# An attention and mixture-of-experts kernel: small VectorE operations moved to PSUM operands

## The chip, the cores and the metric

The kernel runs on the eight cores of one Trainium2 chip, one sequence of the batch on each core, with no traffic between cores. The metric is the device time of the slowest core in microseconds. Median before the change: 140.53 us of 3 runs (140.41 to 140.74).

In all rows PE is TensorE's matmul, PEld its weight load, DVE VectorE, ACT ScalarE, POOL GpSimd, SP the engine that issues the DMAs.

## The reference, cut to what matters

For each of 8 sequences (256 tokens, 128 channels), in float32:

```
x = x + attention(layernorm(x), ctx, ctx, mask)        # 16 heads of 8, with biases
h = layernorm(x)
logits  = h @ router_w                                 # 4 experts
weights = softmax of the two largest logits, 0 for the other two experts
for e in 4 experts:                                    # hidden width 2730 each
    hidden     = silu(h @ gate_w[e] + gate_b[e]) * (h @ up_w[e] + up_b[e])
    expert_out = hidden @ down_w[e] + down_b[e]
    mixed     += weights[:, e] * expert_out
x = x + mixed
```

All experts are computed for all tokens. The routing weights are only multiplied in at the end of each expert.

## The kernel before, in words

The first 37 us of the span are the attention; the change touches nothing of it. What follows is one stream of 44 steps, 11 for each expert (`PAIRS`), on data with channels in the partitions and 256 tokens in the free dimension. A step m takes one pair of hidden chunks of 128 units. The 11th step of each expert (m = 10, 21, 32, 43; called the tail step here) has one whole chunk and the 42 units that are left over.

Each float32 value is split in a high part (fp32r) and a low part, so that one product takes three matmuls: high by high, low by high, high by low. In step m PE issues, by `gate_and_up(m)`: 6 matmuls into `gate_bank[m % 2]`, then 6 into `up_bank[m % 3]` (a tail step has 6 and 3: its gate bank's second half holds the 42 gate units in rows 0 to 41 and the 42 up units from row 64 on). Then by `down(m - 3)` (`LAG` = 3) 6 matmuls into `down_bank[e % 2]`, or 5 for a tail step.

The order of every engine is written out by hand, one queue for each, with semaphores between them:

- ACT in step m: `silu(m)` (L394, two halves, from the gate bank to `gact`), `hidden_high(m - 1)` (L410; for a tail step L405 and L407), `weights_high(m + 3)` (L416).
- DVE in step m: `top_two(m)` (routing, only at m = 0, 3, 4, 5, 6, 9), `hidden(m)` (L664, two halves: (up + bias) times gact, in place in the up bank), `hidden_low(m - 1)` (L681; for a tail step L674 and L677, the last one raising `s_hlo`), and once for each expert `mix(e - 1)` (L690, L696), at m = 19, 25, 36 and after the last step.
- POOL: `low(m)` (L281), the low part of the weights, from `wraw` and `whi`, both in SBUF. Between two of them, once, `second` (L298).
- SP: a load of the step's weights each, in a ring of 6.

The waits of PE at the head of a step are

```python
need(pe, s_silu, m - 1)
if pair == 1:
    need(pe, s_h, m - 1)
```

before the gate products and `need(pe, s_hlo, m - UP_RING + 1)` before the up products. `need(engine, sem, v)` waits until `sem` is at least v, and does nothing for v of 0 or less. `s_h` is raised by `hidden`, `s_hlo` by `hidden_low`, each once a step. pair == 1 are the steps 1, 12, 23 and 34, two after a tail step, whose gate bank is the tail step's.

`top_two` finds the rank of each expert for each token by comparisons of all pairs of the logits, on 128x8 to 128x32 elements, in some 19 DVE instructions with semaphores between those that depend on each other. All its tiles are in SBUF, but for the logits that L610 reads from PSUM. PE waits for its last result, `mixw`, at m = 11 (`transpose_shares`), and the shares go through DRAM to `mixb`, spread over the partitions.

Of the kernel before, what the change touches and what calls it, by code (L numbers as in the profile page):

```python
# [53 lines left out]
def program(nc, x, ctxT, mask, wts, wo_heads, bv, bo, consts, wpair, wlast, biases, dbT, router, shares, out):  # L54
    ctx = ExitStack()
    with ctx:
# [44 lines left out]
        mixed = sb("mixed", [P, S])  # L101
        rw, rsplit = sb("rw", [P, E]), sb("rsplit", [P, 2, E], F32R)
        lg = sb("lg", [P, QT, E])
        cge, cgt = sb("cge", [P, QT, E, E]), sb("cgt", [P, QT, E, E])
        rank, wexp = sb("rank", [P, QT, E]), sb("wexp", [P, QT, E])
        ltop, wsum = sb("ltop", [P, QT]), sb("wsum", [P, QT])
# [11 lines left out]
        tailh = sb("tailh", [P, S])  # L118
# [15 lines left out]
        logit_bank = misc  # L134
        gate_bank, up_bank, down_bank, mix_bank = [bank[0], bank[1]], [bank[2], bank[3], bank[6]], [bank[4], bank[5]], misc
# [99 lines left out]
        def _(pool):  # L235
# [68 lines left out]
        def _(act):  # L304
# [132 lines left out]
        def _(dve):  # L437
# [155 lines left out]
            other = lg[:, :, :].unsqueeze(2).to_broadcast([P, QT, E, E])  # L593
# [4 lines left out]
            def top_two(m):  # L598

# [7 lines left out]
                elif m == 3:  # L607
                    dve.wait_ge(s_rt, 1)
                    logits = logit_bank[:, 0:QT * 2 * E].rearrange("p (t h e) -> p t e h", h=2, e=E)
                    dve.tensor_reduce(lg[:, :, :], logits, AX.X, ALU.add).then_inc(s_top2, 1)  # L610
                elif m == 4:
                    dve.wait_ge(s_top2, 1)
                    dve.tensor_tensor(cge[:, :, :, :], other, own, ALU.is_ge).then_inc(s_top2, 1)
                    dve.tensor_tensor(cgt[:, :, :, :], other, own, ALU.is_gt).then_inc(s_top2, 1)
                    dve.tensor_reduce(ltop[:, :], lg[:, :, :], AX.X, ALU.max).then_inc(s_top2, 1)
                elif m == 5:
                    dve.wait_ge(s_top2, 4)
                    dve.tensor_tensor(cge[:, :, :, :], cge[:, :, :, :], before, ALU.mult).then_inc(s_top2, 1)
                    dve.tensor_tensor(cgt[:, :, :, :], cgt[:, :, :, :], after, ALU.mult).then_inc(s_top2, 1)
                    dve.wait_ge(s_top2, 6)  # L620
                    dve.tensor_tensor(cge[:, :, :, :], cge[:, :, :, :], cgt[:, :, :, :], ALU.add).then_inc(s_top2, 1)
                    dve.wait_ge(s_top2, 7)
                    dve.tensor_reduce(rank[:, :, :], cge[:, :, :, :], AX.X, ALU.add).then_inc(s_top2, 1)
                elif m == 6:
                    dve.wait_ge(s_top2, 8)
                    dve.scalar_tensor_tensor(out=lg[:, :, :], in0=rank[:, :, :], scalar=1.5, in1=lg[:, :, :],
                                             op0=ALU.is_lt, op1=ALU.mult).then_inc(s_top2, 1)
                    dve.wait_ge(s_top2, 9)
                    dve.tensor_reduce(wsum[:, :], lg[:, :, :], AX.X, ALU.add).then_inc(s_top2, 1)
                    dve.wait_ge(s_top2, 10)  # L630

                    dve.scalar_tensor_tensor(out=share[:, :], in0=ltop[:, :], scalar=-2.0, in1=wsum[:, :],
                                             op0=ALU.mult, op1=ALU.add).then_inc(s_top2, 1)
                elif m == 9:
                    dve.wait_ge(s_rexp, 1)
                    dve.scalar_tensor_tensor(out=wexp[:, :, :], in0=rank[:, :, :], scalar=0.5,
                                             in1=second[:, :].unsqueeze(2).to_broadcast([P, QT, E]),
                                             op0=ALU.is_lt, op1=ALU.max).then_inc(s_top2, 1)
                    dve.tensor_scalar(wsum[:, :], second[:, :], 1.0, None, ALU.add).then_inc(s_top2, 1)
                    dve.wait_ge(s_top2, 13)  # L640
                    dve.reciprocal(share[:, :], wsum[:, :]).then_inc(s_top2, 1)
                    dve.scalar_tensor_tensor(out=rank[:, :, :], in0=rank[:, :, :], scalar=1.5, in1=wexp[:, :, :],
                                             op0=ALU.is_lt, op1=ALU.mult).then_inc(s_top2, 1)
# [25 lines left out]
            def hidden_low(m):  # L669
                e, pair = expert_of(m)  # L670
                need(dve, s_down, m - HID_RING + 1)
                if pair == PAIRS - 1:
# [4 lines left out]
                    dve.tensor_tensor(htail[e % 2][UP0:UP0 + TAIL, :], tailh[0:TAIL, :],  # L677
# [6 lines left out]
            def mix(e):  # L684

                dve.wait_ge(s_down, PAIRS * (e + 1))
                dve.wait_ge(s_mixb, 16)
                need(dve, s_add, e)
                by_tile = lambda v: v.rearrange("p (t n) -> p t n", t=QT)
                dve.scalar_tensor_tensor(out=by_tile(mixed[:, :]), in0=by_tile(down_bank[e % 2][:, 0:S]),  # L690
                                         scalar=db_sb[:, e:e + 1], in1=mixb[:, :, e, :],
                                         op0=ALU.add, op1=ALU.mult).then_inc(s_mix, 1)
                dve.wait_ge(s_mix, e + 1)
                if e == 0:
                    dve.wait_ge(s_acc0, QT)
                dve.tensor_tensor(acc[:, :], acc[:, :], mixed[:, :], ALU.add).then_inc(s_add, 1)  # L696
# [14 lines left out]
        def _(pe):  # L711
# [177 lines left out]
            def transpose_shares():  # L889
                pe.wait_ge(s_top2, 16)  # L890
# [9 lines left out]
            def down(m):  # L900
# [3 lines left out]
                if pair == 0:  # L904
                    need(pe, s_mix, e - 1)
# [24 lines left out]
            def gate_and_up(m):  # L930
# [6 lines left out]
                if pair == 1:  # L937
                    need(pe, s_h, m - 1)
# [103 lines left out]
```

## Time and profile before

| | us |
|---|---|
| median of 3 runs | 140.53 |
| span of the slowest core (core 3) in the profiled execution | 138.8 |
| spans of the eight cores | 136.8 to 138.8 |
| PE busy | 127.7 (92%) |
| ACT busy | 115.3 (83%) |
| DVE busy | 108.0 (78%) |
| POOL busy | 99.6 (72%) |
| DMA, 16 engines | 48.6% |

No time of its own is recorded for the profiled execution; the median is 1.7 us above its span. Busy times are from start to end of instructions that overlap on PE, so that 92% is not how near PE is to its peak; the starts of the matmuls tell more. A line number names the code that issues an instruction.

### The profile page before, as it was taken

What the parts mean: (1) busy time and instruction counts of PE and PEld (TensorE: products, weight loads), DVE (VectorE), ACT (ScalarE), POOL (GpSimd) and SP (SyncE); (2) the same over time, 40 slices, a digit from 0 to 9 for tenths busy, and PEclk for the clock granted to TensorE, in tenths of its full rate; (3) what the DMA queues carried; (4) which work ended last, traced back from release to release, by engine and by line L of the source; (5) the groups of instructions that cost most, each with busy time, mean ns of one, the idle gap of its engine ahead of it and who ended that gap; (6) DMA issues with size and microseconds to landing.
All of it is one profiled execution on the core that took longest, in us unless ns stands there. A gap on an engine that the chain in (4) does not pass through costs nothing.

```text
span 138.8 us, 3209 instructions; the slowest of 8 cores (136.8 to 138.8 us)
## 1 busy us (share of the span) xinstructions
PE 127.7 (92%) x1095; PEld 119.4 (86%) x1095; DVE 108.0 (78%) x284; ACT 115.3 (83%) x250; POOL 99.6 (72%) x74
## 2 busy tenths in 40 slices
PE   7399599999799999958999999999999999999990
PEld 5277488887499989958999999999999999999980
DVE  1369999995637999999566869978976877997782
ACT  4358999986389989939699999999999999999550
POOL 3436699992238988965788897899797899889200
PEclk9999999999999999996899999999999999999999
DMA  4839930433003567573479766757656767300001
GB/s 57 186 58 279 314 150 0 112 115 120 0 5 113 116 213 194 161 211 116 115 159 316 209 165 200 214 142 197 187 171 205 196 166 214 101 0 0 5 0 38
DMA packets 8800, 19.14 MB, mean 138 GB/s; under 512 B 1224, under 2 KB 3024, under 8 KB 8784
## 3 DMA queue, kind: packets, MB, share of 16 engines
q1 hardware_dynamic: 8784, 18.94, 48.6%
q8 instruction: 9, 0.15, 0.5%
q14 instruction: 7, 0.06, 0.1%
HBM read 18.80 MB, written 0.14 MB: 136 GB/s over the span
## 4 chain that ended last, share of the span: by engine, by line
PE 70%; DVE 13%; ACT 7%; issue 3%; DMA 3%; POOL 1%; SPq 0%; DVEq 0%; ACTq 0%
PE bank L895 12%; PE bank L896 12%; PE bank L898 12%; PE bank L922 6%; PE bank L916 6%; PE bank L915 6%; PE bank L776 5%; PE bank L792 3%; ACT gact L394 3%; DMA w<-in_wts 3%; PE bank L764 2%; DVE hlo L681 2%; DVE bank L664 2%; PE bank L714 2%; ACT whi L416 2%
## 5 line engine op out<-in xcount | busy, mean ns | idle before, releaser
L281 POOL TENSOR_TENSOR wlo<-wraw,whi 128x768 fp32r<-128x768 f32 (+1 forms) x44 | 80.9, 1840 | 17.0 <-ACT whi L416 15.8
L895 PE MATMUL bank<-xhi,whi 128*128 128x256 f32 x172 | 49.5, 288 | 2.4 <-DVE hlo L681 2.0
L664 DVE SCALAR_TENSOR_TENSOR bank<-bank,wbias,gact 128x256 f32<-128x256 f32 x84 | 37.2, 487 | 17.9 <-ACT gact L394 16.4
L896 PE MATMUL bank<-xhi,wlo 128*128 128x256 f32 x172 | 48.9, 284 | 0.0
L898 PE MATMUL bank<-xlo,whi 128*128 128x256 f32 x172 | 48.6, 283 | 0.0
L394 ACT ACTIVATE gact<-bank,wbias 128x256 f32<-128x256 f32 x88 | 37.1, 479 | 5.4 <-PE bank L898 4.4
L895 PEld LDWEIGHTS bank<-xhi,whi 128*128 128x128 f32 x172 | 33.0, 192 | 3.2 <-DVE hlo L681 2.4
L416 ACT ACTIVATE whi<-wraw 128x768 fp32r<-128x768 f32 (+1 forms) x41 | 34.7, 847 | 0.0
L898 PEld LDWEIGHTS bank<-xlo,whi 128*128 128x128 f32 x172 | 33.0, 192 | 0.0
L896 PEld LDWEIGHTS bank<-xhi,wlo 128*128 128x128 f32 x172 | 32.9, 191 | 0.0
L681 DVE TENSOR_TENSOR hlo<-bank,hhi 128x512 fp32r<-128x512 f32 x40 | 27.3, 683 | 0.2
L410 ACT ACTIVATE hhi<-bank 128x512 fp32r<-128x512 f32 x40 | 24.2, 604 | 3.2 <-DVE bank L664 2.6
L915 PE MATMUL bank<-hhi,whi 128*128 128x256 f32 x84 | 22.3, 286 | 0.0
L916 PE MATMUL bank<-hhi,wlo 128*128 128x256 f32 x84 | 22.3, 285 | 0.0
L922 PE MATMUL bank<-hlo,whi 128*128 128x256 f32 x84 | 17.5, 287 | 0.1
L916 PEld LDWEIGHTS bank<-hhi,wlo 128*128 128x128 f32 x84 | 16.2, 193 | 0.0
L915 PEld LDWEIGHTS bank<-hhi,whi 128*128 128x128 f32 x84 | 16.2, 193 | 0.0
L922 PEld LDWEIGHTS bank<-hlo,whi 128*128 128x128 f32 x84 | 13.4, 194 | 0.3 <-DVE hlo L681 0.3
L339 ACT ACTIVATE prob<-bank,negtop 128x256 f32<-128x256 f32 x32 | 13.3, 502 | 0.0
L516 DVE CUSTOM_DVE_ANT_0 bank<-bank,maskb 128x256 f32<-128x256 f32 x32 | 12.7, 453 | 0.0
L193 POOL TENSOR_TENSOR qhead<-qkpack,cst 128x512 fp32r<-128x512 f32 x7 | 7.1, 1043 | 4.8 <-DVE qkpack L461 4.8
L776 PE MATMUL bank<-cst,prob 128*128 128x128 f32 x64 | 9.5, 274 | 0.0
(121 smaller groups left out, 142.5 us busy)
## 6 DMA issues: line engine op xcount, KB each, us to landing
wraw<-in_wpair SPq DMA_DIRECT2D x40, 384.0 KB, 4.0
wraw<-in_wlast SPq DMA_DIRECT2D x4, 320.0 KB, 3.6
mixb<-shares SPq DMA_DIRECT2D x1, 512.0 KB, 4.8
mask_sb<-in_mask SPq DMA_DIRECT2D x2, 128.0 KB, 3.8
x<-in_x SPq DMA_DIRECT2D x1, 128.0 KB, 2.3
w<-in_wts SPq DMA_DIRECT2D x1, 128.0 KB, 4.2
ctx_sb<-in_ctxT SPq DMA_DIRECT2D x1, 128.0 KB, 4.1
w<-in_wts SPq DMA_DIRECT2D x2, 64.0 KB, 5.8
```

Source lines behind the costliest of these rows:

```text
L281: pool.tensor_tensor(lo[:, 0:w], raw[:, 0:w], hi[:, 0:w].bitcast(F32), ALU.subtract).then_inc(s_w, 1)
L394: ins = act.activation(gact[m % 2][0:rows, c * S:(c + 1) * S], gate_bank[m % 2][0:rows, c * S:(c + 1) * S], ACT.Silu, bias=wbias[0:rows, e ...
L410: act.activation(hhi[m % HID_RING][:, :], up_bank[m % UP_RING][:, :], ACT.Copy).then_inc(s_hhi, 1)
L416: act.activation(whi[m % SPLIT_RING][:, 0:w], wraw[m % RAW_RING][:, 0:w], ACT.Copy).then_inc(s_wha, 1)
L664: ins = dve.scalar_tensor_tensor(out=dst, in0=src, scalar=bias, in1=gate, op0=ALU.add, op1=ALU.mult)
L681: dve.tensor_tensor(hlo[m % HID_RING][:, :], up_bank[m % UP_RING][:, :], hhi[m % HID_RING][:, :].bitcast(F32), ALU.subtract).then_inc(s_hl ...
L895: pe.matmul(dst, hi, xhi[:, :], start=True, stop=False)
L896: pe.matmul(dst, lo, xhi[:, :], start=False, stop=False)
L898: return pe.matmul(dst, hi, xlo[:, :], start=False, stop=True)
L915: pe.matmul(dst, hi[:, at[c]], high[c], start=(pair, c) == (0, 0), stop=False)
L916: pe.matmul(dst, lo[:, at[c]], high[c], start=False, stop=False)
L922: ins = pe.matmul(dst, hi[:, at[c]], low[c], start=False, stop=False)
```

## The change

It gives DVE instructions that had all operands in SBUF at least one operand or the output in PSUM.

- Routing: bank 7 (`misc`), columns 64 to 191, holds the logits' copy, the comparisons, the copy of the rank and the weights. The logits and the rank are now made twice, once in SBUF and once in PSUM, by two more reductions. Counts on `s_top2` go from 16 to 18.
- Tail step: the 42 rows of the product are written to rows 0 to 41 of the second half of the tail step's gate bank, not to `tailh` in SBUF. ACT (L407) and DVE (L677) read them there. So this bank is free only when `hidden_low` of the tail step is through, and the wait of PE at pair == 1 is on `s_hlo` in place of `s_h`.
- Mix: the expert's sum is scaled in place in `down_bank`, and then added to `acc`, in place of going through `mixed` in SBUF. PE's wait before the first down product of an expert is on `s_add` in place of `s_mix`.

```diff
+        lg_ps, cge_ps, cgt_ps = routing(64, QT, E), routing(96, QT, E, E), routing(128, QT, E, E)
+        rank_ps, chosen_ps, wexp_ps = routing(160, QT, E), routing(168, QT, E), routing(176, QT, E)
+        wsum_ps, both_ps = routing(184, QT), routing(188, QT)
...
-                    act.activation(htail[e % 2][0:TAIL, :], tailh[0:TAIL, :], ACT.Copy).then_inc(s_hhi, 1)
+                    act.activation(htail[e % 2][0:TAIL, :], gate_bank[m % 2][0:TAIL, S:2 * S], ACT.Copy).then_inc(s_hhi, 1)
...
-            other = lg[:, :, :].unsqueeze(2).to_broadcast([P, QT, E, E])
+            other = lg_ps.unsqueeze(2).to_broadcast([P, QT, E, E])
...
                     dve.tensor_reduce(lg[:, :, :], logits, AX.X, ALU.add).then_inc(s_top2, 1)
+                    dve.tensor_reduce(lg_ps, logits, AX.X, ALU.add).then_inc(s_top2, 1)
                 elif m == 4:
-                    dve.wait_ge(s_top2, 1)
-                    dve.tensor_tensor(cge[:, :, :, :], other, own, ALU.is_ge).then_inc(s_top2, 1)
-                    dve.tensor_tensor(cgt[:, :, :, :], other, own, ALU.is_gt).then_inc(s_top2, 1)
+                    dve.wait_ge(s_top2, 2)
+                    dve.tensor_tensor(cge_ps, other, own, ALU.is_ge).then_inc(s_top2, 1)
+                    dve.tensor_tensor(cgt_ps, other, own, ALU.is_gt).then_inc(s_top2, 1)
                     dve.tensor_reduce(ltop[:, :], lg[:, :, :], AX.X, ALU.max).then_inc(s_top2, 1)
                 elif m == 5:
...
+                    dve.tensor_tensor(cge[:, :, :, :], cge_ps, before, ALU.mult).then_inc(s_top2, 1)
+                    dve.tensor_tensor(cgt_ps, cgt_ps, after, ALU.mult).then_inc(s_top2, 1)
                     dve.wait_ge(s_top2, 7)
+                    dve.tensor_tensor(cge[:, :, :, :], cgt_ps, cge[:, :, :, :], ALU.add).then_inc(s_top2, 1)
+                    dve.wait_ge(s_top2, 8)
                     dve.tensor_reduce(rank[:, :, :], cge[:, :, :, :], AX.X, ALU.add).then_inc(s_top2, 1)
+                    dve.tensor_reduce(rank_ps, cge[:, :, :, :], AX.X, ALU.add).then_inc(s_top2, 1)
                 elif m == 6:
...
+                    dve.scalar_tensor_tensor(out=chosen_ps, in0=rank_ps, scalar=1.5, in1=lg[:, :, :],
                                              op0=ALU.is_lt, op1=ALU.mult).then_inc(s_top2, 1)
...
+                    dve.tensor_reduce(both_ps, chosen_ps, AX.X, ALU.add).then_inc(s_top2, 1)
+                    dve.wait_ge(s_top2, 12)
+                    dve.scalar_tensor_tensor(out=share[:, :], in0=ltop[:, :], scalar=-2.0, in1=both_ps,
                                              op0=ALU.mult, op1=ALU.add).then_inc(s_top2, 1)
                 elif m == 9:
                     dve.wait_ge(s_rexp, 1)
-                    dve.scalar_tensor_tensor(out=wexp[:, :, :], in0=rank[:, :, :], scalar=0.5,
+                    dve.scalar_tensor_tensor(out=wexp_ps, in0=rank_ps, scalar=0.5,
                                              in1=second[:, :].unsqueeze(2).to_broadcast([P, QT, E]),
                                              op0=ALU.is_lt, op1=ALU.max).then_inc(s_top2, 1)
...
+                    dve.tensor_scalar(wsum_ps, second[:, :], 1.0, None, ALU.add).then_inc(s_top2, 1)
+                    dve.wait_ge(s_top2, 15)
+                    dve.reciprocal(share[:, :], wsum_ps).then_inc(s_top2, 1)
+                    dve.scalar_tensor_tensor(out=chosen_ps, in0=rank[:, :, :], scalar=1.5, in1=wexp_ps,
                                              op0=ALU.is_lt, op1=ALU.mult).then_inc(s_top2, 1)
-                    dve.wait_ge(s_top2, 15)
-                    dve.tensor_tensor(mixw[:, :, :], rank[:, :, :], share[:, :].unsqueeze(2).to_broadcast([P, QT, E]),
+                    dve.wait_ge(s_top2, 17)
+                    dve.tensor_tensor(mixw[:, :, :], chosen_ps, share[:, :].unsqueeze(2).to_broadcast([P, QT, E]),
                                       ALU.mult).then_inc(s_top2, 1)
...
                     if (pair, c) == (PAIRS - 1, 1):
-                        need(dve, s_hlo, PAIRS * e)
-                        dst, src = tailh[0:TAIL, :], gate_bank[m % 2][UP0:UP0 + TAIL, S:2 * S]
+                        dst, src = gate_bank[m % 2][0:TAIL, S:2 * S], gate_bank[m % 2][UP0:UP0 + TAIL, S:2 * S]
...
-                    dve.tensor_tensor(htail[e % 2][UP0:UP0 + TAIL, :], tailh[0:TAIL, :],
+                    dve.tensor_tensor(htail[e % 2][UP0:UP0 + TAIL, :], gate_bank[m % 2][0:TAIL, S:2 * S],
                                       htail[e % 2][0:TAIL, :].bitcast(F32), ALU.subtract).then_inc(s_hlo, 1)
...
-                by_tile = lambda v: v.rearrange("p (t n) -> p t n", t=QT)
-                dve.scalar_tensor_tensor(out=by_tile(mixed[:, :]), in0=by_tile(down_bank[e % 2][:, 0:S]),
-                                         scalar=db_sb[:, e:e + 1], in1=mixb[:, :, e, :],
+                summed = down_bank[e % 2][:, 0:S]
+                by_tile = summed.rearrange("p (t n) -> p t n", t=QT)
+                dve.scalar_tensor_tensor(out=by_tile, in0=by_tile, scalar=db_sb[:, e:e + 1], in1=mixb[:, :, e, :],
                                          op0=ALU.add, op1=ALU.mult).then_inc(s_mix, 1)
...
-                dve.tensor_tensor(acc[:, :], acc[:, :], mixed[:, :], ALU.add).then_inc(s_add, 1)
+                dve.tensor_tensor(acc[:, :], summed, acc[:, :], ALU.add).then_inc(s_add, 1)
...
                 if pair == 0:
-                    need(pe, s_mix, e - 1)
+                    need(pe, s_add, e - 1)
...
                 if pair == 1:
-                    need(pe, s_h, m - 1)
+                    need(pe, s_hlo, m - 1)
```

## Rows read from the trace of the kernel before

**Rows 1.** Page of the profile, span in 40 slices: granted TensorE clock, tenths
```profile
PEclk9999999999999999996899999999999999999999
```

**Rows 2.** Stretches of core 3: busy by engine (instructions), clock, DMA share, GB/s
```profile
64.00:65.00 1.00, 1.00 (x7) 1.00 (x7) 0.98 (x3) 1.00 (x5) 1.00 (x1) 0.50 0.09 34
...
110.00:120.00 10.00, 10.00 (x87) 10.00 (x86) 7.90 (x18) 9.90 (x22) 9.28 (x6) 1.00 0.66 189
```

**Rows 3.** Timeline of PE, core 3: start, duration, engine, line, operation, [idle before]
```profile
49.09 0.28 PE L895 MATMUL bank<-xhi,whi 128*128 128x256 f32 x1
...
56.24 0.28 PE L895 MATMUL bank<-xhi,whi 128*128 128x256 f32 x1
...
60.74 0.28 PE L898 MATMUL bank<-xlo,whi 128*128 128x256 f32 x1
...
62.87 0.39 PE L895 MATMUL bank<-xhi,whi 128*128 128x256 f32 x1 [1.85 <-DVE hlo L681]
...
133.93 0.28 PE L916 MATMUL bank<-hhi,wlo 128*128 128x256 f32 x1
```

**Rows 4.** Timeline of DVE, core 3, around the stall of 62.87
```profile
57.60 1.68 DVE L636 SCALAR_TENSOR_TENSOR wexp<-rank,second 128x8 f32<-128x8 f32 x1
...
61.34 0.88 DVE L664 SCALAR_TENSOR_TENSOR bank<-bank,wbias,gact 128x256 f32<-128x256 f32 x2
...
62.13 0.68 DVE L681 TENSOR_TENSOR hlo<-bank,hhi 128x512 fp32r<-128x512 f32 x1
```

**Rows 5.** Groups by line and form: busy us, mean ns | idle before, releaser
```profile
L281 POOL TENSOR_TENSOR wlo<-wraw,whi 128x768 fp32r<-128x768 f32 x40 | 74.6, 1866 | 16.5 <-ACT whi L416 15.3
...
L696 DVE TENSOR_TENSOR acc<-acc,mixed 128x256 f32<-128x256 f32 x4 | 4.7, 1179 | 0.1
...
L642 DVE SCALAR_TENSOR_TENSOR rank<-rank,wexp 128x8 f32<-128x8 f32 x1 | 1.7, 1737 | 0.0
...
L613 DVE TENSOR_TENSOR cge<-lg 128x32 f32<-128x32 f32 x1 | 1.7, 1714 | 0.0
...
L677 DVE TENSOR_TENSOR htail<-tailh,htail 42x256 fp32r<-42x256 f32 x4 | 1.7, 420 | 0.1
...
L674 DVE TENSOR_TENSOR hlo<-bank,hhi 128x256 fp32r<-128x256 f32 x4 | 1.7, 415 | 0.0
...
L610 DVE TENSOR_REDUCE lg<-bank 128x8 f32<-128x16 f32 x1 | 0.2, 165 | 0.0
```

**Rows 6.** Timeline of PE, core 0: end of the stall and last hhi product
```profile
62.39 0.39 PE L895 MATMUL bank<-xhi,whi 128*128 128x256 f32 x1 [1.86 <-DVE hlo L681]
...
131.95 0.28 PE L916 MATMUL bank<-hhi,wlo 128*128 128x256 f32 x1
```

**Rows 7.** Timeline of PE, core 1, after the first expert's sum
```profile
85.98 0.28 PE L898 MATMUL bank<-xlo,whi 128*128 128x256 f32 x1
...
86.61 0.39 PE L895 MATMUL bank<-xhi,whi 128*128 128x256 f32 x1 [0.35 <-DVE hlo L681]
```

**Rows 8.** Spans and mean granted clock of two cores
```profile
core 1: 137.9 us, clock 0.995
...
core 3: 138.8 us, clock 0.988
```

**Rows 9.** Timeline of PE, core 3: gate products of steps 23, 33, 34 begin
```profile
89.01 0.28 PE L895 MATMUL bank<-xhi,whi 128*128 128x256 f32 x1
...
109.87 0.28 PE L895 MATMUL bank<-xhi,whi 128*128 128x256 f32 x1
...
112.00 0.28 PE L895 MATMUL bank<-xhi,whi 128*128 128x256 f32 x1
```

**Rows 10.** Timeline of DVE, core 3: low parts of steps 21 and 32
```profile
90.31 0.42 DVE L677 TENSOR_TENSOR htail<-tailh,htail 42x256 fp32r<-42x256 f32 x1
...
111.87 0.88 DVE L664 SCALAR_TENSOR_TENSOR bank<-bank,wbias,gact 128x256 f32<-128x256 f32 x2 [0.55 <-ACT gact L394]
...
113.11 0.42 DVE L677 TENSOR_TENSOR htail<-tailh,htail 42x256 fp32r<-42x256 f32 x1
```

More of the change, by code:

```diff
@@ L1 @@
+import math
 from contextlib import ExitStack
@@ L100, in program @@
         acc = sb("acc", [P, S])
-        mixed = sb("mixed", [P, S])
         rw, rsplit = sb("rw", [P, E]), sb("rsplit", [P, 2, E], F32R)
[L103 to L106, printed above, removed]
+        lg, cge = sb("lg", [P, QT, E]), sb("cge", [P, QT, E, E])
+        rank, ltop = sb("rank", [P, QT, E]), sb("ltop", [P, QT])
         share, second = sb("share", [P, QT]), sb("second", [P, QT])
@@ L134, in program, with routing @@
         logit_bank = misc
+        def routing(at, *shape):
+            names = " ".join("tef"[:len(shape)])
+            n = math.prod(shape)
+            kept = misc[:, at:at + n]
+            return kept.rearrange(f"p ({names}) -> p {names}", **dict(zip("tef", shape))) if len(shape) > 1 else kept
+        lg_ps, cge_ps, cgt_ps = routing(64, QT, E), routing(96, QT, E, E), routing(128, QT, E, E)
+        rank_ps, chosen_ps, wexp_ps = routing(160, QT, E), routing(168, QT, E), routing(176, QT, E)
+        wsum_ps, both_ps = routing(184, QT), routing(188, QT)
         gate_bank, up_bank, down_bank, mix_bank = [bank[0], bank[1]], [bank[2], bank[3], bank[6]], [bank[4], bank[5]], misc
@@ L295, in _ @@
                 if m == AHEAD + 7:
-                    pool.wait_ge(s_top2, 11)
+                    pool.wait_ge(s_top2, 13)
                     pool.tensor_tensor(second[:, :], euler[:, :], share[:, :], ALU.pow).then_inc(s_rexp, 1)
@@ L615, in top_two @@
+                    dve.tensor_tensor(cge_ps, other, own, ALU.is_ge).then_inc(s_top2, 1)
+                    dve.tensor_tensor(cgt_ps, other, own, ALU.is_gt).then_inc(s_top2, 1)
                     dve.tensor_reduce(ltop[:, :], lg[:, :, :], AX.X, ALU.max).then_inc(s_top2, 1)
                 elif m == 5:
-                    dve.wait_ge(s_top2, 4)
-                    dve.tensor_tensor(cge[:, :, :, :], cge[:, :, :, :], before, ALU.mult).then_inc(s_top2, 1)
-                    dve.tensor_tensor(cgt[:, :, :, :], cgt[:, :, :, :], after, ALU.mult).then_inc(s_top2, 1)
@@ L620, in top_two @@
-                    dve.wait_ge(s_top2, 6)
-                    dve.tensor_tensor(cge[:, :, :, :], cge[:, :, :, :], cgt[:, :, :, :], ALU.add).then_inc(s_top2, 1)
+                    dve.wait_ge(s_top2, 5)
+                    dve.tensor_tensor(cge[:, :, :, :], cge_ps, before, ALU.mult).then_inc(s_top2, 1)
+                    dve.tensor_tensor(cgt_ps, cgt_ps, after, ALU.mult).then_inc(s_top2, 1)
                     dve.wait_ge(s_top2, 7)
+                    dve.tensor_tensor(cge[:, :, :, :], cgt_ps, cge[:, :, :, :], ALU.add).then_inc(s_top2, 1)
@@ L623, in top_two @@
+                    dve.wait_ge(s_top2, 8)
                     dve.tensor_reduce(rank[:, :, :], cge[:, :, :, :], AX.X, ALU.add).then_inc(s_top2, 1)
+                    dve.tensor_reduce(rank_ps, cge[:, :, :, :], AX.X, ALU.add).then_inc(s_top2, 1)
                 elif m == 6:
-                    dve.wait_ge(s_top2, 8)
-                    dve.scalar_tensor_tensor(out=lg[:, :, :], in0=rank[:, :, :], scalar=1.5, in1=lg[:, :, :],
+                    dve.wait_ge(s_top2, 10)
+                    dve.scalar_tensor_tensor(out=chosen_ps, in0=rank_ps, scalar=1.5, in1=lg[:, :, :],
@@ L627, in top_two @@
                                              op0=ALU.is_lt, op1=ALU.mult).then_inc(s_top2, 1)
[L628 to L632, printed above, removed]
+                    dve.wait_ge(s_top2, 11)
+                    dve.tensor_reduce(both_ps, chosen_ps, AX.X, ALU.add).then_inc(s_top2, 1)
@@ L889, in transpose_shares @@
             def transpose_shares():
-                pe.wait_ge(s_top2, 16)
+                pe.wait_ge(s_top2, 18)
                 pe.transpose(mix_bank[0:QT * E, 0:P], mixw[:, :, :].rearrange("p t e -> p (t e)"), ident).then_inc(s_mixt, 1)
```

5 lines of the change are left out of this document (removed).

## The prediction, made before the changed kernel was run

> **What bounds the kernel now.** I read the page first, for its clock line, then the stretches of ten microseconds, then PE's starts one by one, because PE's busy time can't tell a full engine from one whose instructions overlap. From 70 us to 130 us PE never starves: ten microseconds hold 87 matmuls at full clock [rows 2], and a full step, from one gate product to the next, is 112.00 - 109.87 = 2.13 us for 18 matmuls, 0.118 us each [rows 9]. So in the second part of the kernel only what delays PE's queue costs anything; DVE, ACT and POOL have slack in each step. The page's clock line shows one dip, the 6 and the 8 behind 62.5 us [rows 1]. It is the trace of a stall: PE's last matmul before it starts at 60.74 and the next at 62.87, released by DVE's low part L681 [rows 3].
>
> What made DVE late? From 57.60 to 61.34 it does nothing but `top_two(9)`, six instructions on 2 to 8 elements, 3.74 us [rows 4]. Two of them take 1.68 and 1.74 us, and the first comparison of step 4 takes 1.71 [rows 4, 5]. An instruction on 8 elements has no work for that. L610, as small, but with its input in PSUM, takes 0.165 [rows 5]. What the slow ones share is that both tensor inputs lie in SBUF, and their length is about that of one POOL instruction, 1.87 us [rows 5]: they wait until the POOL subtraction under way is done. L696 shows it too: 4.7 us for four calls [rows 5]. The last one comes when POOL has finished; at the 0.42 of L674 it leaves 1.43 for each of the other three.
>
> **The change part by part.** The sum is made on core 3, the slowest, against its span of 138.8 us; 1.7 us lie between that and the median of 140.53, and I carry them over unchanged.
>
> *Routing.* Step 9 loses the two waits for POOL: 3.74 us become six instructions of about 0.17, with a few semaphores, so some 0.8 to 1.1. In step 4 1.71 become about 0.2. The two added reductions cost under 0.2 each, by L610's row, and all of it lies in DVE's slack: PE's stall was 2.0 us behind a block of 3.74, so a block under 1.7 causes none. What goes on PE:
> - Steps 6 to 8: 56.24 - 49.09 = 7.15 us for three steps of 2.13 [rows 3, 9], so 0.76 is lost in small waits for DVE's low parts. Gone.
> - The stall in step 11: 62.87 - 60.74 - 0.12 = 2.01, and 0.10 more, since the matmul behind a stall starts the flow again with 0.22 instead of 0.118 to its successor. Gone: 2.11.
> - The half clock. After the stall the granted clock is 0.50, that is 1.2 GHz [rows 2]. Core 0 had the same stall and kept 2.4 GHz: from the end of the stall to the last high product it takes 131.95 - 62.39 = 69.56 us, core 3 133.93 - 62.87 = 71.06 [rows 3, 6]. The clock cost 1.50. Gone with the stall.
>
> Together 0.76 + 2.11 + 1.50 = 4.37: core 3 would end at 134.4. What is late next? ACT and POOL both run close behind: POOL's 1.87 in a step of 2.13 has 0.26 to spare, and it is its `low` of the step that PE waits for first. I allow 0 to 0.5 us for that in steps 7 to 11, and take 0.
>
> *Mix.* L696 becomes a PSUM-plus-SBUF addition, about as L674 does it (0.415), so three calls give back some 1.0 us of DVE each. On core 3 they were hidden. On core 1, which kept its clock, one wasn't: 86.61 - 85.98 - 0.12 + 0.10 = 0.61 [rows 7]. So core 1 goes from 137.9 [rows 8] by 0.76 + 2.11 + 0.61 to 134.4 as well, and the two cores are equal. The last call is short already, nothing to gain. The new wait on `s_add` before the down products of e = 2 and 3 is for a sum made five or more steps before: nothing.
>
> *Tail step.* L677 takes 420 ns with both inputs in SBUF for 42x256, L674 415 with one in PSUM for 128x256 [rows 5]; I cost the new operands at nothing. But the bank now stays occupied longer, and this is the dear part. At steps 12, 23 and 34 PE's gate products wait on `s_hlo` for `hidden_low(m - 2)`. In DVE's order that stands behind `hidden(m - 1)`, which needs the up products of step m - 1, and these are PE's own, issued only 0.7 us before it comes to the wait. Between them lie just six down products. In the trace: gate products of step 33 begin at 109.87, those of step 34 at 112.00; DVE starts `hidden(33)` at 111.87, behind ACT's silu, and ends L677, which would be the release, at 113.11 + 0.42 = 113.53 [rows 9, 10]. PE would have to stand from 112.00 to 113.53, plus 0.06 for the release (62.13 + 0.68 = 62.81 to 62.87 [rows 3, 4]), plus 0.10 to start again: 1.69. Everything behind it on PE's queue waits too, and since PE is the bound, none of it is recovered. At step 23 L677 ended at 90.73, 1.72 behind PE's 89.01 [rows 9, 10], but DVE was late then from L696, which becomes shorter: again 1.69. At step 12 the transposition of the shares gives 0.12 more cover, but DVE and ACT come from the routing steps: 1.65. The sum is 5.03. The bounds: below, DVE's chain can't start before the up products are done; even if ACT were always ahead, that takes off 0.4 each, so 1.3 x 3 = 3.9. Above, 1.9 x 3 = 5.7, by the lag of step 23.
>
> **Sum**: 138.8 - 4.37 + 5.03 = 139.5, and with 1.7 around it 141.2 us.
>
> A rule of the Trainium skill bears on the moved operands. The row shows L677 and L674 within 5 ns of each other, SBUF or PSUM [rows 5]. "VectorE: DVE Perf Modes", section on the TRN2 errata, gives a fixed cost of 58 cycles for VectorE from SBUF and 120 from PSUM, at 0.96 GHz. That would be an estimate of 65 ns for each moved operation, 0.2 us more over the three stalls through L677, and a sum of 141.4; the trace doesn't bear it out for instructions of this form, so I leave it out of the sum.
>
> **The rivals.**
>
> *B, the stalls take the clock down again.* For it: one stall of 2.01 us halved the clock on core 3. Against: not on core 0, with the same stall, and the new ones are 1.6 us; the waits of 0.3 us did nothing. The price is 1.50 each, and the slowest core counts, so two or three of the three stalls: 144.2 to 145.7.
>
> *C, on the other side: the wait costs nothing.* DVE's low part of the tail step would have to be done within the 2.13 us of one step. The point from which it decides is the end of L677 against PE's arrival: if it came 3.66 - 2.13 = 1.53 us sooner, all of the gain would remain, 140.53 - 4.37 = 136.2. With stalls of less than 1.4 us each (4.37 / 3) the kernel is already no slower. For it speaks that DVE and ACT have some slack once the routing is short, and that an ACT always ahead gives 1.3. Against it the order in the code: step 33 of the trace has no routing and no mix near it, and still 1.53.
>
> *D, the waits for POOL don't go away.* If not the shared access of SBUF but something else in these instructions made the time, PE would keep the 2.11, 0.76 and 1.50 and get part of the new stalls on top: 140.5 + 5.0 = 145.5. Against it: L610 [rows 5], and the equal length of POOL's instruction.
>
> **How the numbers follow.** A, as summed, 0.58; B 0.22; C in full or mostly (under 140) 0.10; D 0.05; the rest lies between. 0.2% of this kernel is 0.28 us, which is about what a measurement can tell from no change: 140.25 to 140.81. A's own range goes, by the bounds of the stalls (-1.1, +0.7) and of POOL (+0.5), from 140.1 to 142.4; a tenth of it falls within 0.2% and little below. So faster 0.13, same 0.10, slower 0.77. The range is 140.1 to 145.0: it holds A and most of B, and leaves out C and the end of B and D.
>
> **What would show each step.** The DVE rows of the routing at 0.15 to 0.25 us each, with none near 1.7, and L696's successor near 0.42 in all four calls: right on the waits for POOL. No stall of PE in step 11, and no 6 in the clock line near 62 us. Three waits of PE's gate products (L895's successor), each released by the tail's low part (L677's), of some 1.5 to 1.6 us, at the steps 12, 23, 34; if they are missing or under 1 us, C. Slices of clock 0.5 behind one of them: B. PE waiting for POOL's `wlo` in steps 7 to 12: the gain is smaller than summed. The prediction is wrong in its sign if the three stalls together stay under 4.1 us.

## The result and the profile after

The changed kernel takes 142.37 us, the median of five runs, against 140.61 for the kernel before in the same session. The ratio is 1.0126, with a 95% interval of 1.009 to 1.0162: slower by 1.3%. Some executions of any of these kernels are slowed on one die or on both; the ratios leave them out, the medians don't, and the others are called undisturbed below.

From the page of the profiled execution (its own time was 143.8 us, its span 142.0), the engines' busy time and the clock line:

```profile
PE 128.6 (91%) x1095; PEld 120.7 (85%) x1095; DVE 100.6 (71%) x286; ACT 115.2 (81%) x250; POOL 98.8 (70%) x74
...
PEclk9999999999999999999999999999999999888888
```

Set this beside the clock line of before [rows 1]. The dip of the slices around 62 us is gone. New is a shallow one at the end, to which I come back. The spans by core:

```profile
core 0: 139.0 us, clock 0.998
...
core 2: 141.0 us, clock 0.970
core 3: 142.0 us, clock 0.969
...
core 5: 140.7 us, clock 1.000
```

**The routing is short.** DVE on core 3, the whole block of step 9, which was the 3.74 us of before [rows 4]: it starts at 57.15 and the next step's product at 57.85.

```profile
57.15 0.17 DVE L644 SCALAR_TENSOR_TENSOR bank<-bank,second 128x8 f32<-128x8 f32 x1
...
57.69 0.17 DVE L653 TENSOR_TENSOR mixw<-bank,share 128x8 f32<-128x8 f32 x1
57.85 0.88 DVE L671 SCALAR_TENSOR_TENSOR bank<-bank,wbias,gact 128x256 f32<-128x256 f32 x2
```

The groups by line and form on core 3 (busy us, mean ns) answer to the slow rows of before [rows 5]: L620 is the comparison that took 1714 ns, L644 began the block of step 9, L703 is the sum that took 1179, L684 and L681 are the low parts of the tail step.

```profile
L703 DVE TENSOR_TENSOR acc<-bank,acc 128x256 f32<-128x256 f32 x4 | 1.7, 424 | 0.1
L684 DVE TENSOR_TENSOR htail<-bank,htail 42x256 fp32r<-42x256 f32 x4 | 1.7, 418 | 0.1
L681 DVE TENSOR_TENSOR hlo<-bank,hhi 128x256 fp32r<-128x256 f32 x4 | 1.6, 412 | 0.0
...
L620 DVE TENSOR_TENSOR bank<-bank,lg 128x32 f32<-128x32 f32 x1 | 0.2, 189 | 0.0
L644 DVE SCALAR_TENSOR_TENSOR bank<-bank,second 128x8 f32<-128x8 f32 x1 | 0.2, 165 | 0.0
```

**And PE waits somewhere else.** The waits of core 3 (total us, times, longest) have a row that before had not:

```profile
PEld bank L902 <- POOL wlo L288: 5.0, 3, 1.7
...
PE bank L902 <- DVE htail L684: 4.4, 3, 1.5
```

The first row is the same three waits, seen by the weight load that belongs to the matmul and put down to another releaser. PE's starts on core 3 show where they are; each pair is the last down product before the tail's low part is needed, and the first gate product behind it, at steps 12, 23 and 34:

```profile
61.90 0.40 PE L929 MATMUL bank<-hlo,whi 128*128 128x256 f32 x2
63.70 0.36 PE L902 MATMUL bank<-xhi,whi 128*128 128x256 f32 x1 [1.40 <-DVE htail L684]
...
86.59 0.40 PE L929 MATMUL bank<-hlo,whi 128*128 128x256 f32 x2
88.50 0.36 PE L902 MATMUL bank<-xhi,whi 128*128 128x256 f32 x1 [1.51 <-DVE htail L684]
88.69 0.28 PE L903 MATMUL bank<-xhi,wlo 128*128 128x256 f32 x1
...
111.35 0.40 PE L929 MATMUL bank<-hlo,whi 128*128 128x256 f32 x2
113.26 0.35 PE L902 MATMUL bank<-xhi,whi 128*128 128x256 f32 x1 [1.51 <-DVE htail L684]
```

A row "x2" is two matmuls, so the next was due 0.24 later. The gaps are 63.70 - 61.90 - 0.24 = 1.56, 1.67 and 1.67, and each restart adds 88.69 - 88.50 - 0.12 = 0.07: in all 5.11 us. Between 41 and 61 us PE has no wait at all.

The middle of the kernel can be compared without its start and its end: from the first gate product of step 0 to the product that [rows 3] and [rows 6] end with. In the kernel before it begins, on core 3 and on core 0, at

```profile
37.58 0.39 PE L895 MATMUL bank<-xhi,whi 128*128 128x256 f32 x1 [0.37 <-ACT xhi L359]
```

```profile
37.12 0.39 PE L895 MATMUL bank<-xhi,whi 128*128 128x256 f32 x1 [0.37 <-ACT xhi L359]
```

and takes 133.93 - 37.58 = 96.35 on core 3, whose clock fell, and 131.95 - 37.12 = 94.83 on core 0, whose clock didn't. After, on core 0:

```profile
36.95 0.39 PE L902 MATMUL bank<-xhi,whi 128*128 128x256 f32 x1 [0.37 <-ACT xhi L366]
...
134.13 0.28 PE L923 MATMUL bank<-hhi,wlo 128*128 128x256 f32 x1
```

This is 97.18, and it is 97.17 to 97.24 on all six cores that kept their clock. Without the three gaps 97.18 - 5.11 = 92.07 is left; the prediction's gain on core 3 leads to 96.35 - 4.37 = 91.98.

**The shallow dip** is on cores 2 and 3 alone. Stretches of core 3 (busy us with instructions by PE, PEld, DVE, ACT, POOL; then clock, DMA share, GB/s), and behind them one of core 0:

```profile
90.00:100.00 10.00, 10.00 (x87) 10.00 (x86) 7.89 (x17) 9.74 (x19) 7.40 (x4) 1.00 0.55 160
...
120.00:130.00 10.00, 10.00 (x77) 10.00 (x77) 7.18 (x16) 8.59 (x17) 7.82 (x6) 0.81 0.07 25
```

```profile
120.00:130.00 10.00, 10.00 (x87) 10.00 (x86) 7.40 (x17) 8.82 (x18) 8.33 (x5) 1.00 0.00 1
```

In the same ten microseconds core 3 does 77 matmuls and core 0 does 87, both without a gap. On core 3 the middle took 137.29 - 38.08 = 99.21 us in this execution, so the 0.81 cost it 99.21 - 97.18 = 2.03, and without it the span would be 140.0. The slowest cores of the three other undisturbed runs are at 140.1, 140.1 and 140.6.

### The profile page after: what moved, and what is told of

Its sections match the earlier page's. It is cut to its first block, busy times and chain, and to the rows that moved or that the text cites. A ratio compares the mean times of both kernels' runs of the same rounds, so it can differ in the third digit from the quotient of the medians.

```text
span 142.0 us, 3208 instructions; the slowest of 8 cores (138.2 to 142.0 us)
## 1 busy us (share of the span) xinstructions
PE 128.6 (91%) x1095; PEld 120.7 (85%) x1095; DVE 100.6 (71%) x286; ACT 115.2 (81%) x250; POOL 98.8 (70%) x74
## 4 chain that ended last, share of the span: by engine, by line
PE 77%; DVE 8%; ACT 5%; issue 3%; DMA 3%; POOL 1%; SPq 0%; ACTq 0%; DVEq 0%
PE bank L902 14%; PE bank L905 13%; PE bank L903 13%; PE bank L929 6%; PE bank L922 6%; PE bank L923 6%; PE bank L783 5%; PE bank L799 3%; DMA w<-in_wts 3%; PE bank L771 2%; ACT gact L401 2%; PE bank L721 2%; DVE bank L671 1%; DVE qkpack L468 1%; DVE bank L523 1%
## 5 line engine op out<-in xcount | busy, mean ns | idle before, releaser
L671 DVE SCALAR_TENSOR_TENSOR bank<-bank,wbias,gact 128x256 f32<-128x256 f32 x88 | 39.3, 488 | 28.1 <-ACT gact L401 28.0
L423 ACT ACTIVATE whi<-wraw 128x768 fp32r<-128x768 f32 (+1 forms) x41 | 35.2, 859 | 0.0
```

Source lines behind the costliest of these rows:

```text
L423: act.activation(whi[m % SPLIT_RING][:, 0:w], wraw[m % RAW_RING][:, 0:w], ACT.Copy).then_inc(s_wha, 1)
L671: ins = dve.scalar_tensor_tensor(out=dst, in0=src, scalar=bias, in1=gate, op0=ALU.add, op1=ALU.mult)
```

## Experiments

The theory: POOL's waits were real and have gone, and three new waits for the bank, 5.1 us, stand in place of 4.4. The rivals: PSUM operands or the bank itself cost something; the gain comes from another part than the one I named; the clock decides it.

**1. The tail's product back in SBUF**, everything else as changed.

```diff
-  dst, src = gate_bank[m % 2][0:TAIL, S:2 * S], gate_bank[m % 2][UP0:UP0 + TAIL, S:2 * S]
+  need(dve, s_hlo, PAIRS * e)
+  dst, src = tailh[0:TAIL, :], gate_bank[m % 2][UP0:UP0 + TAIL, S:2 * S]
...
   if pair == 1:
-      need(pe, s_hlo, m - 1)
+      need(pe, s_h, m - 1)
```

> The changed kernel with the tail step's product back in its own SBUF tile and PE's wait at pair 1 back on s_h; routing and mix stay in PSUM. Theory T (PE's stalls at steps 12, 23, 34 come from the bank that is held longer): none of the three stalls, DVE's small routing rows at 0.15 to 0.19 us as in the changed kernel, and 1.66 + 1.77 + 1.77 = 5.2 us less than the changed kernel: 136.2 to 137.2 us, faster than the kernel before by 3.5 to 4.4. Rival W (operands in PSUM are dearer all over, the wait is only where it shows): PE waits elsewhere, at 140 us or above.

Measured: 136.44 us beside 140.45, ratio 0.972 (0.9693 to 0.9747). The three gaps are gone, and the middle takes 92.10 us on core 0, where 92.07 was left by subtraction. This is the version that beats both kernels. Its profiled execution took 140.76 us, and its core 3 shows what can be late next. PE's starts, and below them a wait of the same core:

```profile
78.84 0.40 PE L931 MATMUL bank<-hlo,whi 128*128 128x256 f32 x2
81.44 0.39 PE L904 MATMUL bank<-xhi,whi 128*128 128x256 f32 x1 [2.20 <-POOL wlo L289]
```

```profile
ACT whi L424 <- DMA wraw<-in_wpair: 3.8, 1, 3.8
```

A weight load landed late, ACT waited 3.8 us for it, then POOL, then PE, 2.36 us. The other seven cores of that execution end at 133.7 to 135.3, this one at 139.0.

**2. The product in PSUM, but in a bank that the gate products don't need** (the free half of the misc bank; the transposition of the shares moves to step 12).

```diff
-  act.activation(htail[e % 2][0:TAIL, :], gate_bank[m % 2][0:TAIL, S:2 * S], ACT.Copy)
+  act.activation(htail[e % 2][0:TAIL, :], misc[0:TAIL, S:2 * S], ACT.Copy)
...
-  if m == PAIRS:
+  if m == PAIRS + 1:
       transpose_shares()
```

> The changed kernel with the tail step's product in PSUM too, but in the free half of bank 7, so that no gate bank is held and PE's wait at pair 1 is on s_h; the transposition of the shares and their copy move from step 11 to step 12 to keep the engines apart in that bank. Theory T: PSUM as a place costs nothing, only the bank held does: within 0.4 us of no_tail, 136.2 to 137.4; the shares leave one step later, which may make one weight load late and cost up to 0.6. Rival W: as slow as the changed kernel, 141 or above.

Measured: 137.31 us, ratio 0.9765 (0.9731 to 0.9799); none of the three gaps. Core 3 has one wait of 0.2 us at the moved transposition. So it isn't PSUM that costs, but which bank holds the product and who needs that bank next. It is some 0.6 us above experiment 1; the wait accounts for 0.2 to 0.3 of that, the rest I can't place.

**3. The tail part alone** on the kernel before.

```diff
-  dst, src = tailh[0:TAIL, :], gate_bank[m % 2][UP0:UP0 + TAIL, S:2 * S]
+  dst, src = gate_bank[m % 2][0:TAIL, S:2 * S], gate_bank[m % 2][UP0:UP0 + TAIL, S:2 * S]
...
-      need(pe, s_h, m - 1)
+      need(pe, s_hlo, m - 1)
```

> The kernel before with the tail part of the change alone: product in the gate bank, wait on s_hlo. Theory T: PE keeps its 2.1 us stall in step 11 and gets three more, 1.6 to 1.8 at step 12, 1.9 to 2.0 at step 23 (DVE still late from the sum through SBUF), 1.7 at step 34: 5.3 to 5.6 us on top, 145.5 to 147 us, more if the clock falls more often. Rival W: 140 to 141.5.

Measured: a ratio of 1.0468 (1.0432 to 1.0504), the undisturbed runs at 146.86 and 146.87, 6.4 above before. PE's starts on core 0:

```profile
61.15 0.38 PE L893 MATMUL bank<-xhi,whi 128*128 128x256 f32 x1 [1.86 <-DVE hlo L679]
...
63.04 0.63 PE L920 MATMUL bank<-hlo,whi 128*128 128x256 f32 x2
64.57 0.55 PE L893 MATMUL bank<-xhi,whi 128*128 128x256 f32 x1 [0.90 <-DVE htail L675]
...
91.36 0.36 PE L893 MATMUL bank<-xhi,whi 128*128 128x256 f32 x1 [1.70 <-DVE htail L675]
...
116.09 0.36 PE L893 MATMUL bank<-xhi,whi 128*128 128x256 f32 x1 [1.51 <-DVE htail L675]
```

The routing stall of 61.15 and the tail stall of 64.57 come one behind the other, the second with the clock already at half (the down products lie 0.21 apart). On the four cores of this execution whose clock isn't low throughout the second half, the three new gaps sum to 4.7 to 5.3 us. On 10 of 16 cores of the undisturbed runs the mean clock is 0.976, where before has 0.988. Core 0 here, also at 0.976, shows what that is: not a second fall, but one that lasts twice as long, with matmuls 0.21 apart from 62.0 to 68.5 us. It adds little, since on a core at half clock the stall behind it is shorter (1.19 us at 64.57 on core 0, 1.77 on core 4). The middle takes 138.10 - 35.86 = 102.24 us on core 0, which is 5.9 above the 96.35 of before, and 137.54 - 37.21 = 100.33 on core 4, which kept its clock, 5.5 above 94.83. The 0.5 that is missing to 6.4 lies outside the middle.

**4. The routing part alone** on the kernel before.

```diff
-  dve.tensor_tensor(cge[:, :, :, :], other, own, ALU.is_ge)
+  dve.tensor_tensor(cge_ps, other, own, ALU.is_ge)
...
-  dve.scalar_tensor_tensor(out=wexp[:, :, :], in0=rank[:, :, :], scalar=0.5,
+  dve.scalar_tensor_tensor(out=wexp_ps, in0=rank_ps, scalar=0.5,
```

> The kernel before with the routing part of the change alone (tail and mix as before). Theory T: all of the gain is here: no stall in step 11, none in steps 6 to 8, 136.4 to 137.6 us; above no_tail by 0 to 0.6, for the sum of the first expert that waits for POOL behind a late weight load. A rival that gives the mix part a share of the gain on every core: 138 or above.

Measured: 137.56 us, ratio 0.9793 (0.9761 to 0.9824), so 2.9 us better, not the whole 4.0 of experiment 1. The difference is in the sums, which still read `acc` and `mixed` from SBUF. PE's starts on core 6, the slowest, and below them the sum's group:

```profile
77.95 0.40 PE L932 MATMUL bank<-hlo,whi 128*128 128x256 f32 x2
78.84 0.39 PE L905 MATMUL bank<-xhi,whi 128*128 128x256 f32 x1 [0.48 <-POOL wlo L290]
...
83.45 0.28 PE L908 MATMUL bank<-xlo,whi 128*128 128x256 f32 x1
84.31 0.39 PE L905 MATMUL bank<-xhi,whi 128*128 128x256 f32 x1 [0.58 <-DVE hlo L691]
```

```profile
L706 DVE TENSOR_TENSOR acc<-acc,mixed 128x256 f32<-128x256 f32 x4 | 4.7, 1176 | 0.1
```

The sum still takes 1176 ns, and DVE's low part behind it is late for PE by 84.31 - 83.45 - 0.12 = 0.74 us; the gap before it, 0.65, ends on POOL.

**5. The mix part alone** on the kernel before.

```diff
-  dve.tensor_tensor(acc[:, :], acc[:, :], mixed[:, :], ALU.add)
+  dve.tensor_tensor(acc[:, :], summed, acc[:, :], ALU.add)
```

> The kernel before with the mix part of the change alone. Theory T: the three slow sums lose 1.0 us each, but on cores whose clock fell behind the stall of step 11 they were hidden; only cores that kept it give back 0.6. So 140.2 to 140.8, no change. Rival (the 1.1 us between routing_only and no_tail belong to the mix whatever else is in the kernel): 139.5 or below.

Measured: ratio 1.0004 (0.9984 to 1.0024), though the sum fell to 424 ns here too. Alone it is worth nothing: the cores that end last are mostly those whose clock fell, and on these the prediction had the sum hidden. Beside the routing part it is worth 0.9793 - 0.972 = 0.0073, about 1.0 us: it takes away gaps like the two above, of the kind that core 1 had before [rows 7].

**6. Step 9 alone**: experiment 4 with the operands of steps 3 to 6 back in SBUF.

```diff
-  dve.tensor_tensor(cge_ps, other, own, ALU.is_ge)
+  dve.tensor_tensor(cge[:, :, :, :], other, own, ALU.is_ge)
```

> routing_only with the operands of steps 3 to 6 back in SBUF, so that of the routing only the six instructions of step 9 have an operand in PSUM (the two added reductions stay). Theory T: the block of 3.7 us in step 9 alone makes the stall of step 11 and the fall of the clock; both go, and the small waits of steps 6 to 8 stay, 0.8 us and more where the sums of step 6 meet a POOL instruction: 137.7 to 139.5. Rival (it takes the whole of the routing, since DVE comes late out of step 6): the stall of step 11 stays by a third or more, 139.5 or above.

Measured: 139.17 us, ratio 0.9887 (0.9836 to 0.9939). The groups of core 4, the slowest:

```profile
L623 DVE TENSOR_TENSOR cge<-lg 128x32 f32<-128x32 f32 x1 | 1.7, 1708 | 0.0
...
L647 DVE SCALAR_TENSOR_TENSOR bank<-bank,second 128x8 f32<-128x8 f32 x1 | 0.2, 165 | 0.0
```

The comparison waits for POOL as it did, step 9 doesn't, and the stall of step 11 is gone together with the clock's fall, on all eight cores of the profiled execution. So that stall came from step 9's block alone. What is missing to experiment 4 is 0.0094 in the ratio, 1.3 us, and on core 0 it has two halves. One is the small waits: from the gate products of step 5 to those of step 9 it takes 9.20 us here and 8.54 in experiment 4. The other I can't place: without a wait between them, the matmuls start 0.120 us apart instead of 0.119, on all eight cores, so that steps 12 to 43 take 65.87 us instead of 65.20. No other kernel here does that.

**7. Only the comparisons' output in PSUM**, both inputs still in SBUF, on the kernel before.

```diff
-  dve.tensor_tensor(cge[:, :, :, :], other, own, ALU.is_ge)
+  dve.tensor_tensor(cge_ps, other, own, ALU.is_ge)
```

> The kernel before, with the two comparisons of step 4 written to PSUM while both their inputs stay in SBUF, and read from there in step 5. Theory P (it is the second SBUF input that waits for POOL): L613's comparison keeps its 1.5 to 1.8 us, while its multiplication of step 5, now with one input in PSUM, falls from 0.46 to 0.19; the time stays at that of the kernel before. Rival (an output in PSUM is enough, the wait is for writing): the comparison falls to 0.2 us.

Measured, one run: 143.25 us. The groups of core 4, the slowest:

```profile
L634 DVE SCALAR_TENSOR_TENSOR share<-ltop,wsum 128x2 f32<-128x2 f32 x1 | 1.8, 1766 | 0.0
L644 DVE SCALAR_TENSOR_TENSOR rank<-rank,wexp 128x8 f32<-128x8 f32 x1 | 1.7, 1725 | 0.0
L615 DVE TENSOR_TENSOR bank<-lg 128x32 f32<-128x32 f32 x1 | 1.7, 1717 | 0.0
...
L616 DVE TENSOR_TENSOR bank<-lg 128x32 f32<-128x32 f32 x1 | 0.2, 187 | 0.0
```

L615 writes to the bank and still takes 1717 ns: the output decides nothing, the second SBUF input does. L616 has the same form, follows at once and takes 187. And L634, two elements a partition, took 160 ns in the kernel before (L632 there) and 1766 here, though nothing was changed in it. The timelines of POOL and DVE show why, first here on core 4, then before on core 3:

```profile
54.10 1.84 POOL L283 TENSOR_TENSOR wlo<-wraw,whi 128x768 fp32r<-128x768 f32 x1 [0.16 <-ACT whi L418]
54.19 1.77 DVE L634 SCALAR_TENSOR_TENSOR share<-ltop,wsum 128x2 f32<-128x2 f32 x1
```

```profile
53.08 0.16 DVE L632 SCALAR_TENSOR_TENSOR share<-ltop,wsum 128x2 f32<-128x2 f32 x1
53.30 1.85 POOL L281 TENSOR_TENSOR wlo<-wraw,whi 128x768 fp32r<-128x768 f32 x1 [0.46 <-ACT whi L416]
```

Here it begins just behind the start of a POOL instruction and ends with it; before, it ran while POOL was idle. The same holds for the twelve traces of this case, all cores, if the small routing instructions between 42 and 62 us are counted. Of those with two inputs from SBUF that begin while POOL's subtraction runs, 180 of 188 take over 0.4 us and end 0.01 to 0.06 us behind it; the other 8 begin in its last 0.11 us. The 162 that begin outside one take 0.20 at most. Of the 600 with one of two inputs in PSUM, all beside a POOL instruction, none takes over 0.20.

With L634 late, PE has a stall of 1.8 us at 57.40 beside the old one. The middle is 1.6 us longer for it than on core 3 of before; the rest of the 2.5 us that I did not expect is the start of core 4's middle, 38.70 for 37.58.

**8. DVE's low part of the tail step ahead of the next product**, on the changed kernel.

```diff
   e, pair = expert_of(m)
+  if e and pair == 0:
+      hidden_low(m - 1)
   hidden(m)
-  if m >= 1:
+  if m >= 1 and not (e and pair == 0):
       hidden_low(m - 1)
```

> The changed kernel, with DVE's hidden_low of a tail step put ahead of hidden of the next step; every wait stays. Theory T (PE's stall is the length of DVE's queue between the up products and the tail's low part): the low part now waits only for ACT's high part (L407), which ends some 0.35 us behind PE's arrival, then 0.42 for itself and 0.16 for release and restart: stalls of 0.9 to 1.0 in place of 1.66 to 1.77, 2.2 us less than the changed kernel, 139.3 to 140.6. Rival (any wait on the bank costs a fixed amount, or ACT's silu sets the stall): no change, 141.8 to 142.4.

Measured: 140.91 us, ratio 1.0015 (0.9992 to 1.0038), above what I expected by 0.3. The waits of core 3:

```profile
PE bank L904 <- DVE htail L684: 2.9, 3, 1.0
```

The gaps are 1.05, 1.16 and 1.16 instead of 1.56, 1.67 and 1.67: 0.51 shorter each, where 0.79 stood ahead of them in DVE's queue (L671 from 111.46 to L681 at 112.25, in the row shown further down); experiment 9 shows what the rest waits for. With gaps of 1.1 the kernel is level with before. By the point of decision in rival C (1.4) it should have been 0.7 faster: the middle is that, 95.69 on core 3 for 96.35, and the kernel's time isn't. The last part of the next section says why.

**9. ACT's high part ahead of its silu as well.**

```diff
+  if behind_tail:
+      hidden_high(m - 1)
   silu(m)
-  if m >= 1:
+  if m >= 1 and not behind_tail:
       hidden_high(m - 1)
```

> As low_first, and ACT's hidden_high of the tail step is put ahead of silu of the next step as well. Theory T: the tail's high and low parts are done when PE arrives or at most 0.3 us later, silu and hidden of the next step come 0.5 us later, within DVE's slack: the stalls go but for 0.0 to 0.4 us each, and with the tail's product still in the gate bank the time is 136.4 to 137.8. Rival: PSUM as a place for the product costs by itself, 139 or above.

Measured: 138.59 us, ratio 0.9828 (0.9796 to 0.986). Better by 2.3 than experiment 8, but 0.8 above the upper end of what I expected; the three undisturbed runs are at 137.88 to 138.84. The waits of core 2 give the reason:

```profile
PE bank L907 <- ACT gact L401: 1.2, 3, 0.8
```

The silu, pushed back, is now what releases PE's gate products: gaps of 0.33, 0.44 and 0.44 on four cores, and with a second one of 0.87 to 0.95 on the other four. Core 2, the slowest of the profiled execution (140.41 us), also stands 1.65 us at 81.12 for a weight load that landed late, which belongs to neither order. With the product in the gate bank one of two chains is late, whichever goes first.

**10. Experiment 1 with two weight loads issued ahead of the 512 KB load of the mixing shares.**

```diff
   if m == SHARES_AT:
       sp.dma_start(shares, mixT[:, :]).then_inc(s_shares, 16)
+  if m == SHARES_AT + 2:
       sp.wait_ge(s_shares, 16)
```

> no_tail with one more edit: SP doesn't stand behind the store of the shares until it has landed, but issues the weight loads of steps 20 and 21 first and then mixb's load. In no_tail the load of step 20 is issued 3.6 us after the store and runs beside mixb's 512 KB; ACT waited for it on some cores (up to 3.8 us in the profiled execution, where PE stood 2.4 us). Theory L (this load is the next thing late): ACT's wait for wraw goes, and 0 to 0.8 us of the median: 135.6 to 136.4. Rival: the slowest core of a run is another one, with a late start: no change, 136.2 to 136.6.

Measured: 137.05 us, ratio 0.9732 (0.9705 to 0.9759), the same as experiment 1 within the intervals. In microseconds it is above both ranges that I gave; the kernel before, run beside it, was 0.3 higher than beside experiment 1. ACT's wait for the weights is gone, the middle takes 92.15 us on core 0 as before, and the slowest core is one that starts late. So the late load cost something in single executions, and the typical one isn't bound by it.

## Why the prediction came out as it did

The forecast was 141.2 and slower, the result 142.37 and slower. Mechanism, places and sign came out; the size of the rise, 0.7 us, was too small: it is 1.8. The step that missed stands at the end. By its steps:

- *The waits for POOL* (DVE rows of 1.68 to 1.74 us down to about 0.17): shown. Step 9's block takes 57.85 - 57.15 = 0.70, where I said 0.8 to 1.1 for six instructions; there are five, before as after. Experiment 7 shows that it is the second SBUF input, read while POOL's subtraction runs.
- *Steps 6 to 8 and the stall of step 11, 0.76 + 2.11 + 1.50*: 96.35 - 92.07 = 4.28 on core 3, for 4.37. Experiment 1 has it in the whole time: 4.0 us less than before, 136.44, where rival C's full gain was 136.2. POOL's allowance of 0 held in the changed kernel. In experiment 1 three of the eight profiled cores stand 0.55 to 2.36 us for POOL near 80 us.
- *The mix part, 0.61 on core 1 and nothing on core 3*: borne out by experiments 4 and 5, about 1.0 when the routing is mended (I had 0.61 on such a core), 0 alone.
- *The tail step, 5.03*: three gaps where they were put, 1.63 + 1.74 + 1.74 = 5.11 with their restarts. DVE at step 34 runs as in the kernel before [rows 10]:

```profile
111.46 0.88 DVE L671 SCALAR_TENSOR_TENSOR bank<-bank,wbias,gact 128x256 f32<-128x256 f32 x2 [0.55 <-ACT gact L401]
112.25 0.41 DVE L681 TENSOR_TENSOR hlo<-bank,hhi 128x256 fp32r<-128x256 f32 x1
112.69 0.42 DVE L684 TENSOR_TENSOR htail<-bank,htail 42x256 fp32r<-42x256 f32 x1
```

  It ends 1.52 after PE's due time of 111.59, where I had 1.53. The release took 113.26 - 113.11 = 0.15, not the 0.06 that I took from the stall of step 11. That is the small miss in this term.
- *The moved operands at nothing*: L684 takes 418 ns, L677 took 420. The rule of "VectorE: DVE Perf Modes", section on the TRN2 errata, in the Trainium skill would have made it 65 ns longer; these rows don't bear it out.
- *Rival B, a fall of the clock behind each stall*: seldom, if at all. In the profiled execution no core falls to half behind one of the three stalls. Of the 32 cores of the undisturbed runs 5 have a mean clock of 0.988, which is what one fall gives in the kernel before, where 208 of 264 cores have such a mean and the trace shows the fall behind the stall of 2.0 us. Where the 5 fell is not traced. In experiments 8 and 9 some cores have means of 0.983 to 0.987 from a fall before 20 us, and their middle is no longer than that of the others. In two runs a core at 0.988 was the slowest, at 140.1.
- *Rivals C and D* fell with the gaps and with the DVE rows.

**The step that missed** is the last, from one core's sum to the kernel's time. I took core 3 of one execution for the slowest of all. The 1.7 us that I carried over was right: in the four undisturbed runs the time is 1.8 to 1.9 above the longest span. It is this span that is 142.0, 140.1, 140.1 and 140.6, where I had 139.5.

The middle rose by 97.18 - 96.35 = 0.83 (I had 0.66), which gives 0.17 of it. In the profiled execution core 3 began it at 38.08 instead of 37.58, and had 2.03 of low clock on top: 0.83 + 0.50 + 2.03 = 3.4, of which the spans show 142.0 - 138.8 = 3.2; 0.2 came back behind the middle. In the run at the median, 142.37, the slowest core has a clock of 1.000, so no fall lengthened it. From the start of the middle to the end of the span core 0 takes 139.0 - 36.95 = 102.05, so that core, with its 140.6, began at about 38.5. That is the other 0.9.

A late start counts now and didn't before, and the spans and clocks of the runs show why. From the start of the middle to the end, core 3 of before takes 138.8 - 37.58 = 101.2 us with a fallen clock, and core 1 takes 137.9 - 37.60 = 100.3 without. An estimate from these: of the 208 cores of before whose clock fell, the longest span is 139.4, so none began later than 38.2. But in 9 of the 33 undisturbed runs of before there is a core at 0.996 to 1.000 with a span of 138.3 to 139.1, which began at 38.0 or later. In experiment 5 one is traced: start 38.09, clock 1.000, span 137.8. Such a core had no 1.50 to get back. By the terms of the prediction it gains 0.76 + 2.11 + 0.61 = 3.48 and loses 5.03, so 139.1 becomes 140.6. The sum credited the 1.50 to the slowest core, and its one check on a core that kept its clock was core 1, with a start of 37.60. It explains experiment 8 too: its middle, 95.69, is 0.66 shorter than that of a core of before whose clock fell, but 0.86 longer than the 94.83 of one that kept it.

Late starts come without most of the change too. These are the latest of the changed kernel (core 5) and of experiment 7 (core 4), which is the kernel before but for the place of the comparisons:

```profile
38.63 0.38 PE L902 MATMUL bank<-xhi,whi 128*128 128x256 f32 x1 [0.37 <-ACT xhi L366]
```

```profile
38.70 0.39 PE L897 MATMUL bank<-xhi,whi 128*128 128x256 f32 x1 [0.37 <-ACT xhi L361]
```

Three things stay open: what makes a core start late, whether the changed kernel does it more often (four undisturbed runs are few), and why in the kernel before such cores kept their clock; in experiment 7 two of them didn't.

Comparing experiment 1 with the changed kernel by their ratios, 1.0126 - 0.972 = 0.0406, or 5.7 us, the three stalls cost 0.6 more in the kernel's time than their 5.11 on PE. Late starts and an occasional fall of the clock can account for it; the split I haven't measured.

## What to carry to other kernels

When a scratch value moves from SBUF into a PSUM bank that a later matmul writes, it lengthens that bank's life by every instruction that still reads the value: look who waits for the bank, and what stands ahead of the last reader in its engine's queue. Judge a bundle of edits by its parts; here the routing and the mix gave 4.0 us, the tail took 5.7 back, and undoing it gave a kernel 2.8% faster than the one before and 4.0% faster than the changed one. Work a sum for more than one core: the slowest before need not be the slowest after. A small VectorE instruction that takes 1.7 us beside a POOL instruction of 1.9 is a case for one input in PSUM, not for an output there, if what waits for it is on PE's path.

## What the runs showed of the hardware that I had not expected

- Which small instruction with two SBUF inputs waits for POOL is a matter of moment: L634 took 160 ns in one kernel, with POOL idle, and 1766 in the next with the same operands, begun 0.09 us behind the start of a POOL instruction (experiment 7). An edit elsewhere can bring a stall of nearly 2 us that it has nothing to do with.
- The matmuls of experiment 6 start 0.120 us apart on all eight cores, those of every other kernel 0.118 to 0.119 at full clock. Eight steps take 17.16 us for 16.94 to 17.00. I have no cause for it.
- The granted clock took a value of 0.81 on two cores, from 118.8 us on, some 5 us behind the stall that ends at 113.26 and with PE busy since, and stayed there to the end. It cost 2.03 us on core 3. The two other cores of that die stayed at 1.00.
- The half clock came behind a stall of 2.0 us on four cores in five, and behind three of 1.6 to 1.7 on one in six at most. In experiment 3, with the old stall and a new one right behind it, it lasted twice as long where it is traced, 6.5 us. What decides it in the single case I can't say.
